# An attention and FFN block on one core: the weights' transposes in three parts, the last sums turned by PE

**Profiler page.** How to read it: one execution, slowest core, us unless ns; L and a number is a source line. 1 busy time by engine, 2 the same in 40 slices (tenths; PEclk the granted TensorE clock), 3 DMA queues, 4 the chain that set the end, 5 groups by cost and what they waited for, 6 DMA issues and landing times.

```text
span 1017.9 us, 17028 instructions
## 1 busy us (share of the span) xinstructions
PE 977.0 (96%) x5691; PEld 368.6 (36%) x5691; DVE 863.8 (85%) x1233; ACT 701.6 (69%) x1371; POOL 649.0 (64%) x937
## 2 busy tenths in 40 slices
PE   3799999999999999999999999999999999999996
PEld 1232333343333434333343433434343343434333
DVE  7879998989989798988979898897888989788861
ACT  1167776767777676777767677676767767687783
POOL 5748486584856758486684848659484774946253
PEclk8589999999999999999999999999999999999999
DMA  5520111102011120211112011110201212020000
GB/s 166 158 70 27 49 44 57 56 29 72 17 57 57 45 68 19 70 29 58 57 43 66 23 57 42 57 57 29 79 18 50 56 50 64 28 72 3 14 14 34
DMA packets 41322, 52.47 MB, mean 52 GB/s; under 512 B 19217, under 2 KB 26002, under 8 KB 41234
## 3 DMA queue, kind: packets, MB, share of 16 engines
q1 hardware_dynamic: 40610, 50.49, 15.9%
q10 hardware_dynamic: 624, 0.89, 0.3%
HBM read 33.53 MB, written 12.58 MB: 45 GB/s over the span
## 4 chain that ended last, share of the span: by engine, by line
PE 74%; DVE 17%; issue 3%; ACT 3%; DMA 1%; POOL 1%; POOLq 0%; SPq 0%; ACTq 0%; DVEq 0%
PE cps L598 21%; PE scT L586 18%; PE sc L573 16%; DVE negm L834 10%; PE misc L540 6%; PE misc L562 5%; PE misc L548 2%; ACT probs L703 2%; PE misc L553 2%; PE misc L510 1%; DVE hst L906 1%; DVE gt L870 1%; DVE hmag L785 1%; PE misc L504 1%; ACT hT L691 1%
## 5 line engine op out<-in xcount | busy, mean ns | idle before, releaser
L834 DVE TENSOR_REDUCE negm<-sc 128x2 f32<-128x1024 f32 x512 | 608.1, 1215 | 105.5 <-PE sc L573 99.3
L703 ACT ACTIVATE probs<-scT 128x512 f32<-128x512 f32 x996 | 541.7, 595 | 197.2 <-PE scT L586 191.9
L586 PE MATMUL scT<-Q,K 75*128 75x512 bf16 x996 | 382.5, 384 | 3.6 <-ACT probs L703 2.5
L573 PE MATMUL sc<-K,Q 72*128 72x512 bf16 x1024 | 355.9, 387 | 10.3 <-DVE negm L834 8.1
L598 PE MATMUL cps<-probs,V 128*32 128x512 f32 x2048 | 273.6, 606 | 0.5 <-ACT probs L703 0.5
L586 PEld LDWEIGHTS scT<-Q,K 75*128 75x128 bf16 x996 | 97.4, 98 | 262.6 <-ACT probs L703 189.7
L573 PEld LDWEIGHTS sc<-K,Q 72*128 72x128 bf16 x1024 | 100.5, 99 | 99.1 <-DVE negm L834 32.5
L1065 POOL TENSOR_TENSOR hh<-gt,up 128x352 f32<-128x352 f32 x64 | 58.8, 929 | 65.5 <-DVE gt L870 53.8
L1054 POOL TENSOR_TENSOR hh<-hh,hmag 128x704 f32<-128x704 f32 x32 | 53.8, 1680 | 52.0 <-DVE hmag L789 51.8
L1016 POOL TENSOR_SCALAR mp<-negm 128x16 bf16<-128x16 f32 x64 | 18.6, 290 | 92.6 <-DVE negm L834 92.6
L598 PEld LDWEIGHTS cps<-probs,V 128*32 128x32 f32 x2048 | 40.3, 108 | 91.2 <-ACT probs L703 56.4
(11 more groups left out here) (129 smaller groups left out, 1023.2 us busy)
## 6 DMA issues: line engine op xcount, KB each, us to landing
Q<-q_scr SPq DMA_DIRECT2D x64, 288.0 KB
q_scr<-qp SPq DMA_DIRECT2D x48, 128.0 KB, 1.7
K<-k_scr SPq DMA_DIRECT2D x90, 48.0 KB
x_all<-x SPq DMA_DIRECT2D x16, 256.0 KB, 6.8
rep<-d_scr SPq DMA_DIRECT2D x16, 256.0 KB, 3.4
out<-ob SPq DMA_DIRECT2D x16, 256.0 KB, 2.0
qs<-qc SPq DMA_DIRECT2D x15, 160.0 KB, 2.3
k_scr<-kp SPq DMA_DIRECT2D x48, 32.0 KB
```

Source lines behind the costliest of these rows:

```text
L573: nc.tensor.matmul(sc[:, q % NS, :], Q[0:KC, par, h, t * P:t * P + P], K[0:KC, par, h // GH, :], start=True, stop=True).then_inc(s_sc, 1)
L586: nc.tensor.matmul(transposed(b, e), K[0:KM, par, g, c * P:c * P + P], Q[0:KM, par, GH * g + j, :], start=True, stop=True).then_inc(s_scT, 1)
L703: nc.scalar.activation(probs[:, e % NP, :], transposed(b, e), ACT.Exp, scale=SCALE).then_inc(s_exp, 1)
L834: nc.vector.tensor_reduce(negm[:, g, col:col + 2], sc[:, q % NS:q % NS + 2, :], AX.X, ALU.max, negate=True).then_inc(s_max, 1)
```

**Starting point.**

- time, median of 3: 1020.05 us
- profiled execution: 1019.65 us, span 1017.9 us, granted clock 0.98
- PE busy: 977.0 us (96%)
- VectorE (DVE) busy: 863.8 us (85%)
- ScalarE (ACT) busy: 701.6 us (69%)
- GpSimd (POOL) busy: 649.0 us (64%)
- chain that ended last: PE 74%, DVE 17%, issue 3%, ACT 3%, DMA 1%, POOL 1%

**Reference program.**

```python
def fp4_quant_dequant(x):                  # blocks of 16 along the last dim
    scale = jnp.maximum(jnp.max(jnp.abs(xb), axis=-1, keepdims=True) / 6.0, 1e-12)
    idx = jnp.searchsorted(_MID, jnp.abs(xb / scale))
    return _GRID[idx] * jnp.sign(xn) * scale
...
xn = _layernorm(x)
q, k, v = ...                              # projections; rotary on q and k
scores = jnp.einsum('bthd,bshd->btsh', q, k) * scale
probs = jax.nn.softmax(scores, axis=2)
context = jnp.einsum('btsh,bshd->bthd', probs, v).reshape(b, t, 128)
h = silu(fp4_linear(xn, w_gate)) * fp4_linear(xn, w_up)
x = x + context @ Wo.T + bo + fp4_linear(h, w_down)
```

**Patch.** In the head the nine transposes of the FFN's weights, which stood in one block at slot 22 of round -1, stand in three blocks of three, at slots 20, 22 and 24; VectorE computes the magic numbers of x for batch 0 at slot 26 instead of 18; and GpSimd splits the first maxima of batch 0 ahead of the rounding of x instead of behind it. In the tail the first half's sums of the last batch are inverted, stored and spread within round 15, and GpSimd multiplies the first half of the context there. The second half's sums don't go through memory: PE transposes the raw context, VectorE inverts the 32 columns with sums and copies each 16 times, PE transposes that back, and VectorE multiplies and adds. The transposes of the hidden state get three places instead of one, and the down matmuls stand behind the transposes of the inverses.

```diff
-WEIGHTS = 22
+WEIGHTS = (20, 22, 24)
...
@@ sync
-                if "O" in st:
+                if "O" in st and i < NB:
                     gather_sums(sp, i - 1, 1)
...
+                if i == NB - 1:
+                    sp.wait_ge(s_drec, NB)
+                    sp.wait_ge(s_rep, 16 * i)
+                    sp.dma_start(d_scr[:, 0, :], drec[0:64, :]).then_inc(s_dw, 16)
+                    sp.wait_ge(s_dw, 2 * 16 * i + 16)
+                    sp.wait_ge(s_ctxn, i)
+                    sp.dma_start(rep[:, :], repeated(d_scr, 0, 16, S, S, HD)).then_inc(s_rep, 16)
...
@@ tensor
-            def transpose_weights():
...
+            def transpose_weights(k):
+
+                if k == 0:
+                    pe.wait_ge(s_wlate, 16 * 3)
+                    pe.wait_ge(s_wq, 9)
+                r, n = FCH[k]
+                nc.tensor.transpose(scT[:, 0, r:r + n], wf[0:n, k * P:k * P + P], ident[0:n, 0:n])
+                nc.tensor.transpose(scT[:, 1, r:r + n], wf[0:n, (3 + k) * P:(4 + k) * P],
+                                    ident[0:n, 0:n])
+                nc.tensor.transpose(cps[0:n, k * P:k * P + P],
+                                    wf[:, 6 * P + r:6 * P + r + n], ident[:, :]).then_inc(s_wT, 1)
...
+            def finish(b, par):
+
+                context(b, par, SLOTS // 2 - 1)
+                for k in range(2):
+                    unit(("hT", b, k), par).then_inc(ready["hT"], 1)
+                pe.wait_ge(s_ctx, 2 * b + 2)
+                for t in range(TT):
+                    last = nc.tensor.transpose(sc[:, 0, t * P:t * P + P], craw[:, 1, t * P:t * P + P],
+                                               ident[:, :])
+                last.then_inc(s_tail, 1)
+                pe.wait_ge(taken["out"], b)
+                unit(("hT", b, 2), par).then_inc(ready["hT"], 1)
+                pe.wait_ge(s_inv, 2)
+                for t in range(TT):
+                    last = nc.tensor.transpose(sc[:, 1, t * P:t * P + P],
+                                               invs[:, 8 * t:8 * t + 8, :].rearrange("p a c -> p (a c)"),
+                                               ident[:, :])
+                last.then_inc(s_turn, 1)
+                pe.wait_ge(taken["hT"], 3 * b + 3)
+                for c in range(3):
+                    down(b, c)
+                unit(("out", b, 0), par).then_inc(ready["out"], 1)
...
@@ scalar
-                act.wait_ge(s_wT, 1)
+                act.wait_ge(s_wT, 3)
...
-                    if "W" in st and n == WEIGHTS:
+                    if "W" in st and n == WEIGHTS[0]:
                         deviation(2)
                         nc.scalar.activation(warm[:, :], eps[:, :], ACT.Exp)
+                    if "W" in st and n == WEIGHTS[2]:
                         copy_weights()
...
@@ vector
+            def invert_first(b):
+
+                dve.wait_ge(s_dsum, 16 * (2 * b + 1))
+                dve.wait_ge(s_dw, 2 * 16 * b)
+                nc.vector.reciprocal(drec[0:64, :], dsum[0:64, :]).then_inc(s_drec, 1)
+
+            def scale_last(b):
+
+                dve.wait_ge(s_tail, 1)
+                nc.vector.reciprocal(inv[:, :], sc[:, 0, :].rearrange("p (n c) -> p n c", c=16)[:, :, 0]
+                                     ).then_inc(s_inv, 1)
+                dve.wait_ge(s_inv, 1)
+                nc.vector.tensor_copy(invs[:, :, :], each(inv[:, :])).then_inc(s_inv, 1)
+                dve.wait_ge(s_turn, 1)
+                dve.wait_ge(s_cm, 2 * b + 2)
+                nc.vector.tensor_tensor(cm[:, 1, :], cm[:, 1, :], sc[:, 1, :], ALU.mult).then_inc(s_scaled, 1)
+                dve.wait_ge(s_scaled, 1)
+                dve.wait_ge(s_first, 1)
+                nc.vector.tensor_tensor(ctxn[:, :], ctxn[:, :], cm[:, 1, :], ALU.add).then_inc(s_ctxn, 1)
...
+                    if n == 5 and i == NB:
+                        scale_last(i - 1)
+                    if n == 24 and i == NB - 1:
+                        invert_first(i)
...
-                        if n == (18 if i == -1 else 8):
+                        if n == (26 if i == -1 else 8):
                             input_magic(i + 1, 1 - par)
...
-                        if n in (14, 26):
-                            hidden_magic(i, n // 26, par)
+                        if n in (14, 23 if last_batch(i) else 26):
+                            hidden_magic(i, n // 23, par)
...
@@ gpsimd
+                if i == NB - 1:
+                    pool.wait_ge(s_cm, 2 * i + 1)
+                    pool.wait_ge(ready["out"], i)
+                    pool.wait_ge(s_rep, 16 * NB)
+                    nc.gpsimd.tensor_tensor(ctxn[:, :], cm[:, 0, :], rep[:, :],
+                                            ALU.mult).then_inc(s_first, 1)
...
                 split_k(1)
+                split_max(0, 0)
                 pool.wait_ge(s_xm, 1)
                 rounding(flat(0), xmag[:, :], xst, s_xt, 0, s_xq)
-                split_max(0, 0)
                 split_q(1)
```

More of the change, by code:

```diff
@@ L198, in block_kernel @@
         ctxn = sb("ctxn", [P, S])
+        inv = sb("inv", [P, TT * 8])
+        invs = sb("invs", [P, TT * 8, 16])
         xmag = sb("xmag", [P, S])
@@ L270, in block_kernel @@
         s_cmerge = sem("context_merged")
+        s_tail = sem("last_sums_turned")
+        s_inv = sem("last_sums_inverted")
+        s_turn = sem("last_inverses_turned")
+        s_scaled = sem("last_context_scaled")
+        s_first = sem("last_first_half_ready")
         s_xam = sem("x_blockmax")
@@ L313, in in_sc, with hidden_place @@
             return last_batch(b) and e >= 2 * (LAST_SCORES + 2)
+        def hidden_place(b, k):
+            return (scT[:, 0, :], scT[:, 1, :], misc[:, :])[k] if last_batch(b) else misc[:, :]
         def transposed(b, e):
@@ L547, in unit @@
                     for t in range(TT):
-                        last = nc.tensor.transpose(misc[0:n, t * P:t * P + P], hh[:, par, t, r:r + n],
-                                                   ident[:, :])
+                        last = nc.tensor.transpose(hidden_place(b, k)[0:n, t * P:t * P + P],
+                                                   hh[:, par, t, r:r + n], ident[:, :])
                     return last
@@ L602, in context @@
                 last.then_inc(s_pv, 1)
+            def finish(b, par):
[19 more added lines that the diff above has]
+                unit(("out", b, 0), par).then_inc(ready["out"], 1)
             def body(i, par, st):
+                if i == NB:
+                    finish(i - 1, 1 - par)
+                    return
                 us = units(i, st)
@@ L609, in body @@
                 for n in range(0, SLOTS, 2):
-                    if "W" in st and n == WEIGHTS:
-                        transpose_weights()
+                    if "W" in st and n in WEIGHTS:
+                        transpose_weights(WEIGHTS.index(n))
                     for what, k in LAST_ORDER if ended(i, n) else ORDER:
@@ L690, in take @@
                     n = FCH[k][1]
-                    nc.scalar.copy(hT[0:n, k, :], misc[0:n, :]).then_inc(taken[kind], 1)
+                    nc.scalar.copy(hT[0:n, k, :], hidden_place(b, k)[0:n, :]).then_inc(taken[kind], 1)
             def squash(u):
@@ L979, in body @@
                         normalise(i + 2, par)
-                    if n == 5 and "O" in st:
+                    if n == 5 and "O" in st and i < NB:
                         invert_sums(i - 1)
+                    if n == 5 and i == NB:
+                        scale_last(i - 1)
+                    if n == 24 and i == NB - 1:
+                        invert_first(i)
                     if "B" in st:
```

**Estimate beforehand.** Only head and tail could move; between them PE is busy 96% of the span. 1020.05 - 4.2 (tail) - 1.2 (head) gave about 1014.6 us, range 1012.0 to 1017.0, with a 0.92 chance of faster.

**After the run.** Run time went down by 0.82%.

The changed kernel takes 1011.89 us, the median of 4 runs (1011.04 to 1012.14), against 1020.13 us of before in the same comparison (4 runs, 1019.26 to 1021.24): a ratio of 0.9918, 95% interval 0.9904 to 0.9932. The profiled execution took 1011.87 us with a span of 1010.1 us, 7.8 us less than the span of before.

What follows compares the result with a forecast made beforehand.

Steps and rivals of the forecast that it cites:

- this mechanism: Tail, copy of the context to output matmul: 9.7 us, mostly three DMA legs, become 5.5 us with transposes on PE.
- The tail's size: After the last exponential: the tail gives back about 4.2 us, 3.6 to 4.8.
- The replacement: Tail, second half's sums: transposes 0.66, reciprocal 0.4, spreading copy 0.7, transposes 0.66, down matmuls 2.9, handovers 0.2: 5.5 us.
- The head's size: Before batch 0's PE stream is dense: the head is credited with 1.2 us, from -1 to 3.5.
- the price of three transposes at half the clock: Head: three transposes cost about 1.3 us, so each part may again stop VectorE for 0.4 to 1 us.
- The rival on the other side: Start of batch 0: PE keeps half its clock some 14 us longer, loses 7 us, about 1022.5 us; chance of slower 0.02.

**Why the prediction was right in kind and too small in size.**

**The main cause: the last sums of exponentials no longer go through memory.** With the tail of the change alone the kernel took 1014.58 us where the kernel before took 1019.99 in the same comparison, and its tail, from the last context matmuls to the last sum, was 7.71 us long instead of 12.75. With the second half's sums sent through memory again, and all else of the change kept, the tail was 13.04 us and the kernel took 1016.87 us. Of the 5.33 us between 13.04 and 7.71 about 0.9 are output matmuls that met half the clock; the rest is the way through memory. The first half's sums, which that kernel still sends early, are worth some 0.6 us by themselves: its output matmuls started 9.07 us after the gather instead of 9.70. Three transfers in a row of 1.87, 1.76 and 3.33 us (gather, store, spread) are replaced by two groups of four transposes and two VectorE instructions, 0.46, 0.37, 0.44 and 0.65 us. The prediction had this mechanism.

The Trainium skill's page "SBUF — State Buffer", section "The DMA setup-cost knee", says that every transfer pays a roughly fixed 2 us whatever its size. The trace agrees in kind: the gather of 64 x 64 floats took 1.88 us before.

**The tail's size was the first term that was off:** 4.2 us were forecast, with 4.8 as the most, and 5.04 came. The replacement was priced with each group's whole duration as the timeline gives it, or with a neighbour's: 0.66 for the first four transposes (0.46 on the chain), 0.7 for the spreading copy (0.44), 2.9 for the down matmuls (2.68), and the output matmuls at their old 1.17 (0.91, since they now follow the down matmuls without a gap). These four make 0.2 + 0.26 + 0.22 + 0.26 = 0.94 us; the reciprocal and the handovers make another 0.14. Against it stand 0.24 us that the prediction did not have: it said that PE had only the down matmuls to do meanwhile, but PE also transposes the hidden state, and eight of these transposes now stand ahead of those of the raw context. In these traces a group that followed another on PE without a gap added less than its duration (0.46 and 2.68 us), and a group that PE started after a wait added all of it (0.65 us for the four transposes back, as forecast, and 2.94 for the down matmuls before).

The same skill's page "TensorE: Matmul & The Clock Gate", section "Part 4: PE-mode transpose", gives about 275 ns for a 128x128 bf16 transpose in one kernel. The trace agrees for one alone: an fp32 one lasts 0.27 us in the timeline of the changed kernel's head, where the clock was full. But in a row they follow each other by 0.11 us there, and four on the chain of the tail took 0.46 us. The page also says that the result lands in PSUM and so needs a copy by VectorE behind it. Here no copy out of PSUM is made: the reciprocal and the product read it from `sc` directly.

**The head's size was the second, and the larger one:** 1.2 us were forecast, with 3.5 as the most, and 2.7 came, both by the trace (22.44 us from the first maximum to the first transposed score before, 19.71 after) and by the time (1014.58 with the tail alone, 1011.89 with both). The step that failed is the price of three transposes at half the clock, put at 1.3 us, by which each part would stop VectorE again for 0.4 to 1 us. 1.3 us is about three times 0.42, the duration of one transpose in the timeline, where the distance between two counts. The chain of waits of before had the distance already: 0.21 us at half the clock, so three take 0.63. In the changed kernel VectorE stops 0.27 and 0.33 us at the parts, and not 1.2 to 3.

Part of the head's gain was luck with the clock: in the traced execution the second part ran at the full clock and stopped nothing. With one place for the hidden state, which leaves the code of the head as it is, the traced execution had half the clock at all three parts, as the prediction had assumed. VectorE then stopped 0.27, 0.64 and 0.33 us, 1.24 in all, where the forecast of 1.2 us left some 2.2 for the stops (1.69 + 1.72 - 1.2), and the head gave 2.0 us. So the price was too high at half the clock too.

**What made the head shorter** is mostly the later place of the magic numbers of x: put back to slot 18, with the rest of the change kept, VectorE's wait for GpSimd was back with 1.70 us, the head grew by 2.0 us and the time to 1014.22 us. That place needs the earlier split of the first maxima on GpSimd. With the split put back behind the rounding, PE stood at the transpose of the maxima, VectorE waited 4.21 us, and the time was 1015.95 us. The rest, about 0.7 us, fits the three parts of the weights' transposes (22.44 us before, 21.70 with the parts and the split but the early magic numbers), but the clock has a share in it that isn't separated: at half the clock throughout, VectorE's stops were 1.24 us with three parts and 1.72 with one block. A run with one block again took 1013.09 us by the median, but its profiled execution had the full clock at the block and lost nothing, so what the parts bring on the average stays open.

**The rival on the other side,** that PE would keep half its clock 14 us longer at the start of batch 0, fell. The clock was back to full by the window from 56 to 58 us, where before it was still rising between 58 and 60: the rise followed the work. Its price was also added wrongly: 7 us on top of the forecast 1014.6 make 1021.6 us, not 1022.5.

**The three places for the hidden state** were not priced, and they count. With one place the traced tail was 9.09 us instead of 7.71, because the last third's transposes and ScalarE's copy of them (1.11 us together) came onto the chain; the median time, 1012.36 us, shows only 0.5 us of it. Before the change these copies hid behind the transfers.

The sum thus came to 5.04 + 2.73 = 7.8 us, which is the difference of the two spans, against 5.4 forecast. The measured 1011.89 us lies just under the forecast's low end of 1012.0. The two terms at their best, 4.8 and 3.5 us, would have given 1011.75; the range was drawn narrower than its own terms, and the tail, with 5.04, passed its best.

**What to carry to other kernels.**

Where a small result must change its partition layout at the end of a kernel, when PE has little else to do, two groups of transposes around VectorE's work cost about 2 us where gather, store and spread through memory cost 7; then look for the chain that lay hidden behind the transfers, here the copies of the hidden state, and shorten it too. For work that PE does without a gap, take prices from the distance between neighbours on the chain, not from the duration of one instruction. A wait of an in-order engine can be moved behind work that is ready, as that for GpSimd here, but follow what its other consumer on the next engine then waits for: the same move without its companion on GpSimd cost more than it gave (1015.95 us, against 1014.58 with the old head).

**What the runs showed of the hardware that was not expected.**

PE's clock in the head is not the same from run to run. With one and the same code in the head, the window from 33 to 36 us had 0.92 in the changed kernel, 0.85 with the second half's sums through memory and 0.50 with one place for the hidden state, and the head took 19.71, 19.71 and 20.45 us; it had 0.50 in the kernel before and 1.00 with the transposes in one block. All five had 0.50 again in the window from 46 to 50 us. So an experiment on PE work there also measures the clock that it met. In the tail PE fell to half its clock in the run with the sums through memory, in which PE was idle for 4.69 us, from 1005.13 us on, and its eight output matmuls then took 2.09 us. Before the change PE was idle too, 3.64 us ahead of them, and they took 1.17 at the full clock. With the transfers replaced PE waits no longer than 0.47 us in the tail and keeps its full clock to the end.
